# A decoder layer on one core: the attention context turned head by head, by small transfers on three queues, and the first k and v work ahead of the units

**Profiler page.** How to read it: one execution, slowest core, us unless ns; L and a number is a source line. 1 busy time by engine, 2 the same in 40 slices (tenths; PEclk the granted TensorE clock), 3 DMA queues, 4 the chain that set the end, 5 groups by cost and what they waited for, 6 DMA issues and landing times. The chain is left out here.

```text
span 1122.6 us, 19375 instructions
## 1 busy us (share of the span) xinstructions
PE 845.1 (75%) x5804; PEld 754.3 (67%) x5806; DVE 713.9 (64%) x1594; ACT 453.6 (40%) x839; POOL 479.6 (43%) x730
## 2 busy tenths in 40 slices
PE   1899999999999149999999999999600000048885
PEld 0698989989989138999989999989600000036764
DVE  3477878878878227777777777777368810026664
ACT  3445545556453025655556554564211000023432
POOL 5323324223230264654456655452212067716665
PEclk9799999999999669999999999999755555569998
DMA  2800000000000570110000110000000011133231
GB/s 66 193 11 11 19 9 9 19 9 9 9 1 1 88 125 23 29 29 20 20 19 19 28 28 19 9 1 1 0 16 1 0 44 55 53 121 84 81 84 32
DMA packets 48969, 39.14 MB, mean 35 GB/s; under 512 B 7826, under 2 KB 42260, under 8 KB 48672
## 3 DMA queue, kind: packets, MB, share of 16 engines
q1 hardware_dynamic: 44320, 29.57, 11.2%
q0 software_dynamic: 4608, 9.06, 2.5%
HBM read 20.76 MB, written 13.91 MB: 31 GB/s over the span
## 5 line engine op out<-in xcount | busy, mean ns | idle before, releaser
L341 POOL TENSOR_SCALAR kexp<-self_kt,gmask,bkg 64x512 f32<-64x512 f32 x64 | 48.9, 791 | 188.5 <-ACT self_kt L594 188.5
L416 PE MATMUL self_sc<-kexp,qexp 128*128 128x256 f32 x512 | 128.5, 395 | 0.5 <-issue 0.5
L455 PE MATMUL self_po<-vb,self_pts 128*128 128x36 f32 x1024 | 122.1, 276 | 1.6 <-DVE ctx L733 1.6
L455 PEld LDWEIGHTS self_po<-vb,self_pts 128*128 128x128 f32 x1024 | 121.4, 195 | 1.9 <-DVE ctx L733 1.9
L455 PE MATMUL cross_po<-vb,cross_pts 128*128 128x36 f32 x1024 | 121.0, 275 | 2.0 <-DVE cross_c L733 2.0
L416 PE MATMUL cross_sc<-kexp,qexp 128*128 128x256 f32 x512 | 122.1, 381 | 0.3 <-issue 0.3
L455 PEld LDWEIGHTS cross_po<-vb,cross_pts 128*128 128x128 f32 x1024 | 120.2, 193 | 2.3 <-DVE cross_c L733 2.3
L639 ACT ACTIVATE cross_pts<-cross_pt 128x512 f32<-128x512 f32 x128 | 68.9, 589 | 106.1 <-PE cross_pt L428 106.1
L709 DVE TENSOR_REDUCE cross_mx<-cross_sc 128x16 f32<-128x1024 f32 x64 | 78.4, 1225 | 51.3 <-PE cross_sc L416 50.5
L416 PEld LDWEIGHTS self_sc<-kexp,qexp 128*128 128x128 f32 x512 | 95.7, 195 | 18.6 <-issue 8.0
L416 PEld LDWEIGHTS cross_sc<-kexp,qexp 128*128 128x128 f32 x512 | 94.0, 191 | 17.8 <-issue 7.8
(11 more groups left out here) (193 smaller groups left out, 1759.3 us busy)
## 6 DMA issues: line engine op xcount, KB each, us to landing
sorted_rows<-pad SPq DMA_DIRECT2D x1, 4752.0 KB, 20.9
row<-sorted_rows SPq DMA_DIRECT2D x72, 66.0 KB, 1.9
self_xin<-x_tiles_dram SPq DMA_DIRECT2D x16, 256.0 KB, 2.8
cross_xin<-x_rows_dram SPq DMA_DIRECT2D x16, 256.0 KB, 2.6
cross_ct<-ctx_turned_dram SPq DMA_DIRECT2D x16, 256.0 KB, 2.6
ctxt<-ctx SPq DMA_DIRECT2D x56, 64.0 KB, 3.1
w<-w_dram SPq DMA_DIRECT2D x2, 1024.0 KB, 5.8
out_dram<-orow,row POOLq DMA_INDIRECT x72, 2.3
```

The lines of the kernel that those rows point to most:

```text
L341: nc.gpsimd.tensor_scalar(m.kexp[64:128, fu, :, 1, g, :], kt[64:128, :].rearrange("p (b k) -> p b k", b=UB), m.gmask[64:128, g:g + 1], m.b ...
L416: last = nc.tensor.matmul(sc[c % 2][:, jj, :, b, :], m.qexp[:, u, 2 * c + b, 2 * jj:2 * jj + 2, :], m.kexp[:, u, 2 * c + b, jj, :, :], sta ...
L455: last = nc.tensor.matmul(po[:, 2 * OW * 2 * h:2 * OW * 2 * (h + 1)], pts[:, c % 2, jj, g, :], m.vb[:, u, c, h, :, :, :], start=True, stop ...
```

**Starting point.**

| what | value |
|---|---|
| median of three runs | 1122.43 us (1122.08 to 1124.6) |
| profiled execution | 1124.42 us, its span 1122.6 us |
| TensorE busy over the span | 845.1 us (75%) |
| 372 to 400 us | TensorE busy 2.08 of 28.00 us, granted clock 0.50 |
| 400 to 441 us | TensorE busy 30.22 of 41.00 us, granted clock 0.82 |
| 441 to 735 us | TensorE busy 293.96 of 294.00 us, granted clock 1.00 |
| first cross scores start | 417.05 us |

**Reference program.**

```python
x = x + self_attention(layernorm(x), ...)          # 16 heads of 8, time bias, gates, softmax
x = x + cross_attention(layernorm(x), ctx, mask)   # 16 heads of 8, keys and values from ctx
xt = layernorm(x); probs = softmax(xt @ Wg)        # 8 experts, top capacity per expert
x = x + weight * (gelu(xt @ W1[e]) @ W2[e])        # the one expert of each token
```

**Modification.** The first slot is turned by 32 transfers of one slot each: 12 on the sync queue, 12 on ScalarE's and 8 on GpSimd's. The sync queue then loads unit 1 and issues 32 transfers for the second slot, 32 for the next six and 32 for the eight odd ones, before the loads of units 2 and 3. Four waits of GpSimd, before slots 0, 1, 2 and 5, replace the two for halves. The k and v projections of unit 0, and the spreading of their results, leave the units' steps and stand in front of all units on each engine.

```diff
+            pieces = [(q, d) for q in range(UT) for d in range(HD)]
+            by_sp, by_act, by_pool_ = pieces[:12], pieces[12:24], pieces[24:]
...
-        def turn_context(eng, j, q, moved):
-            rows = 64 * j + 16 * q
-            for d in range(HD):
-                eng.dma_start(m.ctxt[d:P:HD, H // 2 * j:H // 2 * (j + 1), q, :], m.ctx[rows:rows + 16, :, d, :]).then_inc(moved, 16)
+        def turn_context(eng, j, pieces, first, past, moved):
+            for q, d in pieces:
+                rows = 64 * j + 16 * q
+                eng.dma_start(m.ctxt[d:P:HD, H // 2 * j + first:H // 2 * j + past, q, :], m.ctx[rows:rows + 16, first:past, d, :])\
+                    .then_inc(moved, 16)
...
             load(0, 0)
             if cross:
-                for q in range(UT - 1):
-                    turn_context(sp, 0, q, ctx_moved[0])
+                turn_context(sp, 0, by_sp, 0, 1, first_by_sp)
             load(1, 1)
             if cross:
-                for q in range(UT):
-                    turn_context(sp, 1, q, ctx_moved[1])
+                turn_context(sp, 0, pieces, 1, 2, second_moved)
+                turn_context(sp, 0, pieces, 2, H // 2, third_moved)
+                turn_context(sp, 1, pieces, 0, H // 2, odd_moved)
             load(2, 0)
             load(3, 1)
...
                 if known(i) and i == 0:
-                    turn_context(pool, 0, UT - 1, ctx_moved_by_pool)
-                    pool.wait_ge(ctx_moved_by_pool, 16 * HD)
-                    pool.wait_ge(ctx_moved[0], 16 * HD * (UT - 1))
+                    pool.wait_ge(first_by_pool, 16 * len(by_pool_))
+                    pool.wait_ge(first_by_sp, 16 * len(by_sp))
+                    pool.wait_ge(first_by_act, 16 * len(by_act))
+                if known(i) and i == 1:
+                    pool.wait_ge(second_moved, 16 * len(pieces))
                 if known(i) and i == 2:
-                    pool.wait_ge(ctx_moved[1], 16 * HD * UT)
+                    pool.wait_ge(third_moved, 16 * len(pieces))
+                if known(i) and i == 5:
+                    pool.wait_ge(odd_moved, 16 * len(pieces))
...
-            if not cross:
+            if cross:
+                turn_context(pool, 0, by_pool_, 0, 1, first_by_pool)
+                spread_k(0, 0)
+            else:
                 normalize_x(0, 0)
             units(pool, cross_unit if cross else self_unit)
...
+            if cross:
+                pe.wait_ge(c_loaded[0], 16)
+                project_k(0, 0, 0)
+                project_v(0, 0)
             units(pe, unit)
...
+            if cross:
+                turn_context(act, 0, by_act, 0, 1, first_by_act)
+                copy_k(0)
+                spread_k(0, 0, range(G))
             units(act, unit)
...
                 lay_table(nc, m, m.maskf, laid)
+                spread_v(0, 0)
```

**Forecast.** Context turning and the sync queue's issues bound the start of cross attention: the third unit's sum comes 24.5 us late, 1.5 to 2 given back, the early start lost. Forecast 1145 us, 8 in 10 between 1133 and 1155.

**Effect.** The kernel now needs 2.4% more time.

The changed kernel takes 1150.17 us (median of four, 1149.61 to 1152.28) against 1122.76 us before: the ratio is 1.0245, with a 95% interval of 1.0227 to 1.0263. It is slower by 27.4 us.

A forecast was written before the change was run, and what follows sets the result against it.

The forecast's parts named there:

- The load's place and the path behind it: Cross attention, sync queue: third unit's load of x issued at 442.7, 26 us later; addition, sum and q projection wait.
- The price of a small issue: Sync queue's turning transfers: 0.55 us per issue for the first 44, 0.65 for six-head ones, 0.70 for odd heads.
- From the issue to the sum: Third unit's x: 2.6 us to land, 1.3 for the addition, so the sum near 446.6, 24.5 us late.
- What was to be given back: Work run ahead during the wait for the sum, above all the second pair's scores, gives back 1.5 to 2 us.
- The early start lost in this wait: First head's copy near 384 instead of 395.60, k and v work another 3 us; lost waiting for third unit's x.
- moves little: Second head's product, at 405.82 before, moves little despite the early start; its transfers land near 402.6.
- The other side: Small issues cost almost nothing, transfers overlap, third load leaves before 405, first copy's 12 us survive: 1110 us; faster 0.06.

**Why the prediction was right, and which of its terms were off.**

**The main cause.** The changed kernel is slower because the load of x for the third unit stands behind 108 turning transfers on the sync queue instead of 56, and an issue with 8 KB holds that queue as long as one with 48 KB, 0.64 us. The load is issued 72.26 us into the cross-attention pass (counted from its first load of x) instead of 43.62, VectorE's sum for that unit comes 28.2 us later, and the queries and everything behind them wait for it. The pass takes 470.36 us instead of 442.68. With 32 issues less for the same bytes the kernel took 1132.08 us instead of 1150.17; with this one load put ahead of the last 64 transfers, 1132.87; with both, 1123.01, no different from the kernel before. The two are needed together because the third slot, too, comes later behind the small transfers: with the load alone put ahead the sum waited for that slot, copied 53.5 us into the pass instead of 46.4, and with the issues alone made fewer it still waited for the load. With the old turning and only the k and v work in front it took 1122.36.

**The load's place and the path behind it: right.** The prediction followed the sync queue transfer by transfer, found that it reaches this load some 26 us later than before (28.6 in the trace), and from there the addition, the sum and the q projection. The trace shows just this chain: GpSimd's addition waited 22.93 us for the load, VectorE's sum 30.68 us for the addition, and TensorE's q projection 18.74 us for the sum.

**The price of a small issue: too low.** The prediction estimated 0.55 us for the one-slot transfers, 0.65 for the six-slot ones and 0.70 for the odd ones. Measured: 12 in 7.72 us (0.64), then 0.64, 0.64 and 0.67. Together the 108 took 70.1 us and not 67.4. The idea that one slot's bytes make an issue cheaper than six slots' failed: 8 KB and 48 KB cost the queue the same. Only issues with 64 KB took longer, 0.67 us here and 0.70 to 0.78 in the kernel before.

**From the issue to the sum: too short.** It took 2.6 us to land and 1.3 for the addition in the prediction; GpSimd began 3.65 us behind the issue, and the sum 1.36 us later, 1.1 us more in all. The load itself left 72.3 us into the pass where the prediction's terms give 69.7, so nearly all of the 2.7 us above came through; together this makes a sum 28.2 us later instead of 24.5.

**What was to be given back: too much.** The prediction had 1.5 to 2 us from the second pair's scores, done ahead of the sum. From the sum to the end of the pass the kernel before took 393.60 us and the changed one 393.09, so 0.5 us came back. The q projection did follow the sum by 0.75 us instead of 2.07, but after the wait that projection took 2.08 us, at a granted clock of 0.50 (447.9 to 450 us), where it had taken 1.02 at a clock of 1.00 before.

These terms, all off to the same side, make up the 5 us by which 1145 was under the measured time; the range, 1133 to 1155, held it.

**The early start lost in this wait: right, but not all of it.** The first slot was copied 11.52 us into the pass instead of 22.61, and the k and v work in front brought the first scores forward by 2.9 us in the kernel with the old turning. Neither shows in the time. But the wait for the load is only one of two reasons. With fewer issues and the load put ahead (1123.01 us) the kernel was still no faster than before, because the second slot came no earlier than before (32.44 against 32.08 us into the pass), and TensorE makes the second unit's product ahead of the first unit's queries. The prediction saw that the second slot's product "moves little" and did not draw from it that the first slot's gain would end there. With two slots in the first small transfers on top of both, at no more issues, the kernel took 1109.85 us, 12.8 less than before.

**The other side.** The prediction gave 0.06 to a faster kernel, by small issues that cost almost nothing. With 8 KB in each, the DMA engines were busy for 0.09 of the stretch and the queue issued no faster than with 48 KB.

The Trainium skill, in "DMA: Bandwidth & Descriptors", section "Issuing engines are not separate DMA queues", says that starting transfers from several engines saves only the sequencer's time to start them, "which is usually small relative to the DMA itself". That time is saved in this case: 32 issues over three queues took 8.6 us from the first to the end of the last, where 32 on the sync queue alone took 20.4 to 20.9. That it is small does not hold for these transfers: at 8 KB the start took 0.64 us beside 1.7 us to land, and it was the starts, one behind another, that the kernel waited for.

**What to carry to other kernels.**

Before cutting transfers finer so that the first piece lands sooner, multiply the number of issues by what the timeline shows for one of them, and look which load stands behind them on the same queue and who waits for it. A piece that lands early is worth only what the next thing in the engine's order lets through: here the second slot, needed ahead of the first unit's queries, decided. Merging the transfers behind and putting the load ahead of the last of them took away the loss of 27 us, and only two slots in each of the first 32 small transfers, on top of that, made a gain of 13.

**What the runs showed of the hardware.**

- In the changed kernel the issue of one of these transfers between two tiles held the sync queue 0.64 to 0.67 us with 8, 48 or 64 KB, at DMA shares of 0.09, 0.50 and 0.75; with two slots, 16 KB, twelve took 7.87 us. With 64 KB it was not always the same: 24 took 18.64 us before (0.78 each, a DMA share of 0.89 from 374 to 380 us and 0.75 from 381 to 392) and the next 32 took 22.36 (0.70 each, a share of 0.75 from 395 to 416). What makes this difference stays open. Loads from memory of 256 KB were issued in 0.33 to 0.43 us when the queue was quiet. All the turning transfers step over the partitions in the same way; whether that is what their issue costs was not tried.
- For the turning transfers of the changed kernel the trace puts the issue at 0.49 to 0.79 us and the landing at 1.7 to 3.7 us behind it. The Trainium skill, in "Perfetto Trace Analysis", section "DMA Instruction — HWDGE (DVE, Sync)", says that the profiled time of such an instruction ends when the issuing sequencer is free and leaves the moving of the data out; the two ranges agree with it.
- Work moved forward can leave what stood behind it at the lower clock. Before, TensorE waited 2.88 us for the first unit's queries, made the value projection in 1.98 us and then the first scores in 2.58; the granted clock was 0.69 from 414.5 to 420 us. With that projection moved in front of the units the same wait of 2.88 us ends at the scores themselves, and they took 3.43 us in the changed kernel and 3.78 in all five experiments; eight such scores took 1.89 us at a clock of 1.00 (422.42 us, before).
- In the run with the old turning and only the projections in front the clock was 0.50 (1.2 GHz) from 411 to 417 us and 0.57 from 417 to 420, and the 2.9 us by which the scores began earlier were gone at the q projection (52.28 us into the pass, 51.15 before). The clock is one part of this: the third slot's copy waited 4.66 us for its transfers, so the sum came only 0.2 us earlier, and the q projection followed it by 3.42 us instead of 2.07.
